# Feed-forward: the down weight's 128-wide Hadamard by butterflies on POOL; gate and residual applied ahead of the last slice; last down projections reordered

## The diff under test

POOL takes the 128 columns of every block of the next slice's down weight through seven levels of butterflies, two operations each, between `raw_dn` and a new buffer `flown_dn`; TensorE only transposes the result. The weight is transposed at steps 5 and 7 of a slice. The load of the down weight goes ahead of the up and gate loads. In the last slice VectorE multiplies `acc` by the gate and adds the residual before the slice's down projections come (`base`), and each down projection is multiplied by the gate and added (`finish`). The last two down projections are both issued behind the last up/gate step. The loop over pairs of slices is written out.

```diff
+        flown_dn = sb("flown_dn", [P, KB, EB * P])
+        last_y = flown_dn[:].rearrange("p (a k) n -> p a (k n)", a=2)
...
+        DN_AT = (5, 7)
+        PREPS = UG_STEPS + EB
...
+        def order():
+            for e in range(NE):
+                for j in range(BE):
+                    downs = []
+                    if j % EB == 0 and (e or j):
+                        downs.append(e * B + j // EB - 1)
+                    if e == LAST and j == BE - EB:
+                        downs = []
+                    if e == LAST and j == BE - 1:
+                        downs.append(NE * B - 2)
+                    yield e, j, downs
...
+            sp.dma_start(t["raw_dn"][:], down_cols[1]).then_inc(s["dn_loaded"], 16)
             load(1)
-            sp.dma_start(t["raw_dn"][:], down_cols[1]).then_inc(s["dn_loaded"], 16)
             for b in range(2):
                 sp.dma_start(x1[b][:], x1_by_batch[b]).then_inc(s[f"x1_loaded{b}"], 16)
                 sp.dma_start(out_gate[:, b, :], t["out_gate_d"][b].partition_broadcast(P)).then_inc(s[f"og_loaded{b}"], 16)
-            with sp.Fori(2, NE) as e:
-                sp.wait_ge(s["prep_psum"], e * WEIGHT_STEPS - 2 * WEIGHT_STEPS + 2 * EB)
+            for e in range(2, NE):
+                sp.wait_ge(s["flown"], (e - 1) * FLIES)
+                sp.dma_start(t["raw_dn"][:], down_cols[e]).then_inc(s["dn_loaded"], 16)
+                sp.wait_ge(s["prep_psum"], (e - 2) * PREPS + UG_STEPS)
                 load(e)
-                sp.wait_ge(s["prep_psum"], e * WEIGHT_STEPS - WEIGHT_STEPS - 1)
-                sp.dma_start(t["raw_dn"][:], down_cols[e]).then_inc(s["dn_loaded"], 16)
             for b in range(1, B):
+                sp.wait_ge(s["acc_based"], b * NT)
+                if b + 1 < B:
+                    sp.dma_start(x1[(b + 1) % 2][:], x1_by_batch[b + 1]).then_inc(s[f"x1_loaded{(b + 1) % 2}"], 16)
                 sp.wait_ge(s["out_done"], b * NT)
                 sp.dma_start(out_by_batch[b - 1], acc[:, (b - 1) * NT:b * NT, :]).then_inc(s["out_stored"], 16)
...
+            def down(n_):
+                e, b = divmod(n_, B)
+                half = b % 2
+                hi, lo = slots[e % 2][2:4]
                 pe.wait_ge(s["act_split"], n_ * EB + EB + 2)
+                if e:
+                    pe.wait_ge(s["prep_lo"], e * PREPS)
...
+            def prep(e, n):
+                at = (e - 1) * PREPS + n
+                if at >= 2:
+                    pe.wait_ge(s["prep_lo"], at - 1)
+                if n < UG_STEPS:
+                    pe.wait_ge(s["ug_loaded"], 32 * e)
+                    which, ib = divmod(n, EB)
+                    for kb in range(KB):
+                        ins = nc.tensor.transpose(prep_bank[n % 2][:, kb * P:(kb + 1) * P],
+                                                  t["raw_ug"][:, which, ib, kb * P:(kb + 1) * P], t["ident"][:])
+                else:
+                    pe.wait_ge(s["flown"], e * FLIES)
+                    ib = n - UG_STEPS
+                    for ht in range(KB):
+                        ins = nc.tensor.transpose(prep_bank[n % 2][:, ht * P:(ht + 1) * P],
+                                                  flown_dn[:, ht, ib * P:(ib + 1) * P], t["ident"][:])
+                ins.then_inc(s["prep_psum"], 1)
+            for e, j, downs in order():
                 b, ib = divmod(j, EB)
-                e = pair * 2 + odd
-                if j == 0 and not first:
-                    pe.wait_ge(s["prep_lo"], (e - 1) * SPLITS + 2 * EB + 1)
-                up_gate(pair * STEPS + w, slots[odd], b, ib)
-                if not (last and odd):
-                    if j == 0:
-                        pe.wait_ge(s["ug_loaded"], 32 * e + 32)
-                    if j == 2 * EB:
-                        pe.wait_ge(s["dn_loaded"], 16 * e + 16)
-                    if j:
-                        pe.wait_ge(s["prep_lo"], e * SPLITS + 1 + sum(not is_turned_down(i) for i in range(j - 1)))
-                    if j > 2 * EB:
-                        pe.wait_ge(s["wdt_done"], e * TURNS + sum(is_turned_down(i) for i in range(j)))
-                    weight_step(nc, t, j, prep_bank[j % 2]).then_inc(s["prep_psum"], 1)
-                if ib == 0 and not first:
-                    n_ = pair * 2 * B + w // EB
-                    before = (w // EB - 1) % (2 * B)
-                    if b == 1:
-                        pe.wait_ge(s["prep_lo"], e * SPLITS + 1)
-                    down(n_ - 1, slots[before // B], before % 2)
-            def tail():
-                down(NE * B - 1, slots[1], (B - 1) % 2)
-            on_loop(pe, step, tail)
+                if j == 0 and e:
+                    pe.wait_ge(s["prep_lo"], (e - 1) * PREPS + UG_STEPS)
+                up_gate(e * BE + j, slots[e % 2], b, ib)
+                if e < LAST and prep_of(j) is not None:
+                    prep(e + 1, prep_of(j))
+                for n_ in downs:
+                    down(n_)
+            down(NE * B - 1)
...
-                    if is_turned_down(j):
-                        nc.scalar.activation(t["wd_t"][:], prep_bank[j % 2][:], ACT.Copy).then_inc(s["wdt_done"], 1)
...
-                    if last:
-                        dve.wait_ge(s["acc_done"], i + 3)
-                        nc.vector.tensor_tensor(acc[:, at, :], acc[:, at, :], out_gate[:, b % 2, :],
-                                                ALU.mult).then_inc(s["out_gated"], 1)
-                        dve.wait_ge(s[f"x1_loaded{b % 2}"], 16 * (b // 2 + 1))
-                        dve.wait_ge(s["out_gated"], at + 1)
-                        nc.vector.tensor_tensor(acc[:, at, :], acc[:, at, :], x1[b % 2][:, tt, :],
-                                                ALU.add).then_inc(s["out_done"], 1)
-            def step(pair, w, first, last):
-                odd, j = divmod(w, B * EB)
-                b, ib = divmod(j, EB)
-                e = pair * 2 + odd
-                n_ = pair * 2 * B + w // EB
-                activations(pair * STEPS + w, e, n_, b % 2, ib)
-                if ib == 0 and not first:
-                    accumulate(n_ - 1, (b - 1) % B, last and w > B * EB)
-                if not (last and odd) and not is_turned_down(j):
-                    dve.wait_ge(s["prep_hi"], e * SPLITS + sum(not is_turned_down(i) for i in range(j + 1)))
-                    hi, lo = weight_parts(slots[1 - odd], j)
-                    nc.vector.tensor_tensor(lo, weight_source(j, prep_bank[j % 2]), hi.bitcast(F32),
-                                            ALU.subtract).then_inc(s["prep_lo"], 1)
-            on_loop(dve, step, lambda: accumulate(NE * B - 1, B - 1, True))
+            def base(b, tt):
+                at = b * NT + tt
+                if tt == 0:
+                    dve.wait_ge(s[f"og_loaded{b % 2}"], 16 * (b // 2 + 1))
+                    dve.wait_ge(s[f"x1_loaded{b % 2}"], 16 * (b // 2 + 1))
+                    dve.wait_ge(s["acc_done"], (LAST - 1) * B * NT + (b + 1) * NT + 2)
+                nc.vector.tensor_tensor(acc[:, at, :], acc[:, at, :], out_gate[:, b % 2, :],
+                                        ALU.mult).then_inc(s["acc_gated"], 1)
+                dve.wait_ge(s["acc_gated"], at + 1)
+                nc.vector.tensor_tensor(acc[:, at, :], acc[:, at, :], x1[b % 2][:, tt, :],
+                                        ALU.add).then_inc(s["acc_based"], 1)
+            def finish(b):
+                for tt in range(NT):
+                    n = b * NT + tt
+                    i = (LAST * B + b) * NT + tt
+                    dve.wait_ge(s["y_psum"], i + 2 * NT + 1)
+                    if n >= 2:
+                        dve.wait_ge(s["out_done"], n - 1)
+                    nc.vector.tensor_tensor(last_y[:, tt % 2, :], y_bank[tt % 2][:], out_gate[:, b % 2, :],
+                                            ALU.mult).then_inc(s["acc_done"], 1)
+                    dve.wait_ge(s["acc_done"], i + 3)
+                    dve.wait_ge(s["acc_based"], n + 1)
+                    nc.vector.tensor_tensor(acc[:, n, :], last_y[:, tt % 2, :], acc[:, n, :],
+                                            ALU.add).then_inc(s["out_done"], 1)
+            def close(n_):
+                if n_ < LAST * B:
+                    accumulate(n_)
+                else:
+                    finish(n_ - LAST * B)
+            for e, j, downs in order():
+                activations(e, j)
+                n = prep_of(j)
+                if e < LAST and n is not None:
+                    dve.wait_ge(s["prep_hi"], e * PREPS + n + 1)
+                    hi, lo = prep_parts(e + 1, n)
+                    nc.vector.tensor_tensor(lo, prep_source(n), hi.bitcast(F32), ALU.subtract).then_inc(s["prep_lo"], 1)
+                for n_ in downs:
+                    close(n_)
+                if e == LAST:
+                    b, ib = divmod(j, EB)
+                    for tt in range(ib * NT // EB, (ib + 1) * NT // EB):
+                        base(b, tt)
```

(88 more changed lines are left out.)

## The program it belongs to

```python
def fwht(x):                     # normalised Walsh-Hadamard transform over the last dim
    ...
n = SU_ug.shape[0]
x = input.reshape(-1, n)                             # 2048 tokens x 512
x = fwht(x * SU_ug) / SCALE
x_up = x @ W_up.T * (Wscale_ug[:INTER] * SCALE)      # INTER = 2048
x_gate = x @ W_gate.T * (Wscale_ug[INTER:] * SCALE)
x = silu(x_gate) * x_up
x = fwht(x * SU_dp) / SCALE                          # 2048-wide
x = x @ W_down.T * (Wscale_dp * SCALE)
...
h = _layernorm(x, axis=-1) * (1 + ca) + sa
x = x + ga * attention(h)
h = _layernorm(x, axis=-1) * (1 + cb) + sb
x = x + gb * ffn(h)                                  # 4 batches x 512 tokens x 512
```

## Where the time went without the edit

| What | Value |
|---|---|
| Median of three runs | 1162.59 us |
| Span of the profiled execution | 1160.1 us |
| PE busy over the span | 1051.1 us (91%) |
| Mean granted TensorE clock | 0.968 |
| Feed-forward stage, first to last matmul | 590.31 to 1154.2 us |
| PE, VectorE, ACT, POOL busy in 820 to 880 us | 60.00, 25.61, 7.72, 0.00 us |
| Granted clock in 820 to 880 us | 1.00 |
| Hadamard matmuls on TensorE (L958), mean of one record | 590 ns, two records each |
| Butterfly on POOL in the attention stage (L905), 128x512 | 1343 ns mean |
| Multiply by gate (L1585), add residual (L1589) on VectorE | 692 ns each |
| VectorE's scalar multiply ahead of the split (L1562) | 751 ns |

### One profiled run, no edit

The page is one execution under the profiler, slowest core; times in us unless marked ns, Lnnn a source line. Parts: engine busy times, 40 slices in busy tenths (PEclk is TensorE's granted clock), DMA queues, the critical chain, the costliest instruction groups (busy, mean ns, idle before and its releaser), DMA issues.

```text
span 1160.1 us, 17218 instructions
## 1 busy us (share of the span) xinstructions
PE 1051.1 (91%) x5381; PEld 786.7 (68%) x5381; DVE 658.2 (57%) x1077; ACT 477.9 (41%) x1085; POOL 315.1 (27%) x421
## 2 busy tenths in 40 slices
PE   3788898898989987799599999999999999999997
PEld 1466566566656654576368788888888888788775
DVE  4477877887888767355634443434434434443466
ACT  3277877777778878365521111111111111111000
POOL 1336764665666565264420000000000000000000
PEclk8899999999999997799899999999999999999999
DMA  6242335244433335443040010000000100000033
GB/s 241 55 128 64 101 101 158 63 119 125 134 100 81 119 101 146 182 155 127 38 145 37 19 37 19 0 36 18 36 18 0 54 0 36 18 1 1 0 120 116
DMA packets 44992, 88.42 MB, mean 76 GB/s; under 512 B 4924, under 2 KB 9344, under 8 KB 43400
## 3 DMA queue, kind: packets, MB, share of 16 engines
q1 hardware_dynamic: 42120, 81.45, 23.2%
q10 hardware_dynamic: 2688, 6.29, 1.4%
q0 software_dynamic: 128, 0.03, 0.0%
HBM read 45.80 MB, written 16.79 MB: 54 GB/s over the span
## 4 chain that ended last, share of the span: by engine, by line
PE 47%; DVE 2%; issue 1%; DVEq 0%
PE bank L1481 30%; PE bank L1495 14%; PE bank L958 1%; PE bank L951 1%; DVE acc L1581 1%; PE bank L956 1%; DVE acc L1585 0%; DVE act_f L1562 0%; DVE pair_x_hi L1567 0%; DVE acc L1589 0%; DVE pair_x_lo L1569 0%; DVEq L1580 0%; DVEq L1588 0%; DVEq L1560 0%; DVEq L1562 0%
## 5 line engine op out<-in xcount | busy, mean ns | idle before, releaser
L608 ACT ACTIVATE probs<-bank,neg_max 128x512 f32<-128x512 f32 x256 | 177.4, 693 | 78.6 <-DVE neg_max L792 71.2
L1562 DVE SCALAR_TENSOR_TENSOR act_f<-bank,ffn_scale,act_f 128x512 f32<-128x512 f32 x64 | 48.1, 751 | 252.0 <-PE bank L1481 252.0
L792 DVE TENSOR_REDUCE neg_max<-bank 128x1 f32<-128x512 f32 x256 | 170.8, 680 | 22.5 <-PE bank L397 22.2
L1538 ACT ACTIVATE act_f<-bank,ffn_scale 128x512 f32<-128x512 f32 x64 | 44.1, 689 | 335.5 <-PE bank L1481 335.5
L397 PE MATMUL bank<-stack 96*128 96x512 f32 x256 | 129.9, 509 | 42.4 <-ACT probs L608 34.8
L890 POOL TENSOR_SCALAR_AFFINE_SELECT probs_t<-probs_t 128x128 f32<-128x128 f32 x256 | 91.0, 357 | 174.9 <-ACT probs_t L586 173.7
L1581 DVE TENSOR_TENSOR acc<-bank,acc 128x512 f32<-128x512 f32 x128 | 88.2, 689 | 54.7 <-PE bank L1495 54.5
L586 ACT ACTIVATE probs_t<-bank 128x128 f32<-128x128 f32 (+3 forms) x256 | 112.1, 438 | 13.3 <-PE bank L422 11.4
L422 PE MATMUL bank<-ident,probs 128*128 128x128 f32 x640 | 116.7, 282 | 0.1
L397 PEld LDWEIGHTS bank<-stack 96*128 96x128 f32 x256 | 49.9, 195 | 86.0 <-ACT probs L608 65.1
L1495 PE MATMUL bank<-wdn_hi,pair_x_hi 128*128 128x512 f32 x256 | 104.3, 407 | 3.6 <-DVE pair_x_lo L1569 2.1
(11 more groups left out here) (178 smaller groups left out, 1879.8 us busy)
## 6 DMA issues: line engine op xcount, KB each, us to landing
stack<-qk_parts SPq DMA_DIRECT2D x192, 128.0 KB, 2.4
wdn<-in_L_ffn_W_down SPq DMA_DIRECT2D x4, 1024.0 KB, 4.9
attn_d<-attn_out SPq DMA_DIRECT2D x16, 256.0 KB, 2.0
tile_b<-in_L_wmod SPq DMA_DIRECT2D x4, 1024.0 KB, 6.4
wd_d<-wdn SPq DMA_DIRECT2D x4, 1024.0 KB, 4.0
xs<-in_L_attn_x SPq DMA_DIRECT2D x4, 1024.0 KB, 6.7
x_d<-xs SPq DMA_DIRECT2D x16, 256.0 KB, 4.0
raw_dn<-wd_d SPq DMA_DIRECT2D x8, 512.0 KB, 3.5
```

The source lines that it names most:

```text
L608: nc.scalar.activation(probs[:, u % NPB, :], s_bank[s_of[u]][:], ACT.Exp, bias=neg_max[:, g % 2, u:u + 1], accum_out=row_sum[:, g % 2, u:u ...
L792: nc.vector.tensor_reduce(neg_max[:, g % 2, u:u + 1], s_bank[s_of[u]][:], AX.X, ALU.max, negate=True).then_inc(s["neg_max_done"], 1)
L1538: nc.scalar.activation(act_f[:, ib % 2, :], g_bank[ib % 2][:], ACT.Silu, scale=fs[:, 1, bass.ds(e * EB + ib, 1)]).then_inc(s["silu_done"], 1)
L1562: nc.vector.scalar_tensor_tensor(out=f, in0=u_bank[ib % 2][:], scalar=fs[:, 0, bass.ds(e * EB + ib, 1)], in1=f, op0=ALU.mult, op1=ALU.mult ...
```

## Timing with the edit

Slower: a run takes 0.75% more time than it did.

The changed kernel takes 1173.9 us, the median of four runs (1168.68 to 1174.95), beside 1162.55 us (1161.94 to 1165.83) for the kernel before. The ratio is 1.0075, with a 95% interval of 1.005 to 1.01. It is slower, by a little under one per cent.

What follows compares the result with a forecast made beforehand. The prediction took TensorE's matmul stream to bound the feed-forward stage, with VectorE's queue taking over at the end. Its terms, -12.0 + 1.5 - 1.6 - 2.3 = -14.4 us, gave 1148.2 us, range 1144.8 to 1151.8.

Steps and rivals of the forecast that it cites:

- POOL idles here, 19 us of butterflies fit a window of 49 us, so they should hide: Feed-forward stage: 14 butterflies a slice at 1.34 us, 19 us, hide within six up/gate steps and three down projections, some 49.
- Hadamard matmuls removed, -12.0 us: Feed-forward stage, seven slices: 14 f32 Hadamard matmuls removed, each costing 0.86 us, for -12.0 us; the transposes stay.
- The first transposes wait some 1.5 us for their weight: Start of the feed-forward stage: down weight loaded first, so the first transposes wait for the gate weight, +1.5 us.
- Two VectorE operations instead of three for each tile in the last slice, -1.6 us for batches 0 and 1: Last slice's down projections: VectorE takes 1.4 us a tile instead of 2.12, ending TensorE's waits of about 1 us; -1.6.
- The tail, -2.3 us: Batch 2's down projection to VectorE's end: 21.7 us instead of 25.0, some given back by a possible clock fall; -2.3.
- with hardly a gap: Feed-forward stage: TensorE sets the time, about 0.227 us per 512-column matmul at clock 1.00, almost without gaps until the end.
- The strongest way to slower: Short strides make a butterfly 4.0 us; 56 us exceed 49, TensorE waits 7 us in six slices; near 1190, slower 0.05.

## Looking back

### Why the prediction was wrong

The prediction was 1148.2 us, between 1144.8 and 1151.8: faster by 14.4 us. Measured was slower, by 11 us.

**The main cause.** The time rose from 1162.55 to 1173.9 us because POOL's butterflies hold up VectorE. While butterflies run, VectorE's cast (0.43 us) and subtraction (0.69 us) of the activations, which go from SBUF to SBUF, take up to 1.33 and 1.67 us; in one down projection of each of seven slices the accumulation that frees a PSUM bank comes late, and TensorE waits 1.9 us, in three of the seven cases with a stretch at the lower clock behind. With two waits added that move the same butterflies away from those moments, the kernel took 1160.35 us, beside 1164.38 for the kernel before in the same set of runs; with six of seven levels left out, 1159.25 us. Butterflies on scratch data that nobody waits for, added to the kernel before, took it to 1179.48 us. VectorE's new order, the weight's split ahead of the accumulation, makes each of these waits about 0.6 us longer: with the order of the kernel before restored and the butterflies as they are, the kernel took 1166.11 us.

**POOL idles here, 19 us of butterflies fit a window of 49 us, so they should hide: wrong, and this step decided the outcome.** The sizes were right: 14 operations of 1.04 to 1.70 us took 18.1 to 18.8 us, and TensorE never waited for their result. What was left out is what a running POOL does to another engine. The prediction asked whether POOL had time, and not whose operations would run beside it. It cost 17.3 us: the seven down projections took 59.1 us in all, and 41.8 with the levels left out. About 12.7 of these are the waits and 4.6 the lower clock behind three of them, an estimate from the 7.8 us that the four without it took. The trace of the kernel before shows the effect, in its attention stage, where POOL is busy. From the groups by line of VectorE in 60 to 480 us (busy us, mean ns):

```profile
L694 DVE TENSOR_TENSOR qk_swap<-qk_swap,rope_sin 128x512 f32<-128x512 f32 x29 | 38.0, 1309 | 0.0
L706 DVE TENSOR_TENSOR qk_parts<-qk_rot,qk_parts 128x512 fp32r<-128x512 f32 x29 | 27.9, 963 | 0.0
L702 DVE CAST qk_parts<-qk_rot 128x512 fp32r<-128x512 f32 x29 | 20.9, 722 | 32.5 <-POOL qk_rot L882 28.2 <-DMA stack<-qk_parts 4.3
L723 DVE TENSOR_TENSOR attn_out<-bank,inv_t 128x512 f32<-128x512 f32 x16 | 10.9, 678 | 4.9 <-ACT inv_t L579 4.9
```

Operations of 128x512 with two inputs from SBUF average 963 and 1309 ns there, against 693 ns where POOL is idle, and the cast 722 against 427; the one with an input from PSUM keeps its 678. The means mix two cases: of the 29 subtractions (L706), the 11 beside a butterfly (L905) took 1.15 to 1.66 us, and the 18 others 0.67 to 0.68. That was there to be read.

The Trainium skill, "SBUF — State Buffer", section "Who interferes with whom", says that a VectorE instruction with two SBUF inputs contends with a GpSimd instruction that reads SBUF. It says that a cast can enter a two-port mode and then contends too. Of two that contend, it says, the one that issues first holds the ports for its whole length and the other fully blocks. The traces agree: beside butterflies of about 1.3 us the cast and the subtraction stretched to 1.30 and 1.64 us, the operations with a PSUM input did not, and the one cast that began ahead of its butterfly kept its 0.43 us. That the ports are the means is the page's statement; the runs show the overlap, and which operations it touches.

**Hadamard matmuls removed, -12.0 us: right, a little too small.** They were worth 12.7 us. But 1.7 came back, because transposes now stand directly ahead of 14 more up/gate steps, whose first matmuls then run slower (5.57 us a step instead of 5.44).

**The first transposes wait some 1.5 us for their weight: right.** They waited 1.6.

**Two VectorE operations instead of three for each tile in the last slice, -1.6 us for batches 0 and 1: right.** It was -1.5, 5.75 us a down projection instead of 6.49.

**The tail, -2.3 us: right in kind, too small.** It gained 4.1 us, 20.9 instead of 25.0. VectorE's queue sets the end, as forecast, and TensorE did wait 2.2 us for a bank. Of the difference, 1.8 us, 0.7 is that VectorE's operations followed one another faster than assumed (1.33 us a pair instead of 1.4). The other 1.0 was set aside for a fall to the lower clock behind the wait, and in the profiled execution the clock stayed up. That is luck: with the butterflies moved and with the order restored, the same tail had the fall and took 22.1 and 22.0 us.

**What the sum left out besides, about 7 us.** It took TensorE to run on as before in the down projections of slices 0 to 6, "with hardly a gap". VectorE has only some tenths of a microsecond to spare ahead of each accumulation. With the weight's split ahead of it, the down projection at step 2 of a slice took 5.98 instead of 5.56 us; with the accumulation first again it took 5.57. Those at steps 4 and 6 took 5.73 instead of 5.57. The transposes that had stood ahead of them, and given VectorE 0.35 us, are at odd steps now. No run moved them back, but the kernel before has one such down projection without transposes ahead, at the start of its last slice, and it took 5.73 us, which fits but does not prove it. So without the hold-up by POOL the kernel still misses the forecast: 1160.35 and 1159.25 us lie above its upper bound of 1151.8.

**The strongest way to slower was the wrong one.** It was that short strides make a butterfly three times as dear, so that TensorE waits for its result. They did not. The first levels, with strides of one and two elements, were the cheapest, at 1.04 us where VectorE did not disturb them.

What stays open is why the stages ahead of this one, whose code is the same, ended up to 7 us apart in the six profiled executions, and why the clock fell behind some waits and not behind others of the same length.

### What to carry to other kernels

An idle engine is not free to use. Before work is moved to POOL, list VectorE's operations that take both inputs from SBUF, or copy and cast from SBUF to SBUF, see which of them stand ahead of something TensorE waits for, and place POOL's work behind them with a wait. Here two waits on the semaphore of the subtraction were enough. A second engine's slack is to be measured like the first one's: here VectorE was busy 43% of the time and had only some tenths of a microsecond to spare at every second step. With the work so placed, the changed kernel took 0.9958 of the time of the kernel before (0.9938 to 0.9978), instead of 1.0075.

### What was not expected of the hardware

TensorE's waits of 1.8 to 1.9 us for an accumulation were followed by a fall to the lower clock (matmuls 0.43 us apart instead of 0.227) in three cases of seven, and not in the other four. The length of the wait alone does not decide it. Behind a wait of 1.85 us for a weight the clock fell once; behind the wait of 2.2 us in the tail it fell in two of four profiled executions; behind the tail's wait of 2.1 us it fell in the kernel before, and not with butterflies on scratch data beside it. The 13 waits of 1.3 to 1.7 us for an accumulation, with the order restored and with butterflies beside the kernel before, had no fall behind them, nor had the shorter ones. A fall in a down projection cost about 1.5 to 1.6 us, nearly as much as the wait. Both sides of the hold-up pay: the butterfly beside the subtraction took 1.70 us instead of 1.28.
